# Unread identity products on TensorE in the gaps of a gated-recurrence layer

### What is the reference?

```python
params = ...                       # five bitlinear products of silu(c)
s_msa, sc_msa, g_msa, s_mlp, sc_mlp, g_mlp = split(params, 6)
mx = layernorm(x) * (1 + sc_msa) + s_msa
i = bitlinear(mx, wi, ni)
f = sigmoid(bitlinear(mx, wf, nf))
i = silu(i) * (1 - f)
o = scan(h_t = f_t * h_(t-1) + i_t)            # along the 512 tokens
g = bitlinear(mx, wg, ng)
o = rmsnorm(o, gn) * silu(g)
x = x + g_msa * bitlinear(o, wo, no_)
mlp_in = layernorm(x) * (1 + sc_mlp) + s_mlp
gate, y = split(bitlinear(mlp_in, wm1, nm1), 2)
x = x + g_mlp * bitlinear(silu(gate) * y, wm2, nm2)
```

### Which lines change?

`idle_products` multiplies bf16 constants (512 columns of `k_b`) by the identity into a bank of PSUM that holds nothing needed at that point; nobody reads the result. Fourteen blocks of 6 to 12 such products, and some waits for semaphores of VectorE, ScalarE or GpSimd ahead of them, are put into TensorE's list. All other instructions stay.

```diff
+            def idle_products(n, bk):
+
+                for _ in range(n):
+                    T.matmul(bank(bk), ident_b, k_b[:, 0:512], start=True, stop=True)
+
+            pe.wait_ge(S["masks_ready"], 1)
+            idle_products(9, 3)
+
             def input_columns(b):
...
                 if b:
                     input_columns(0)
+                else:
+                    idle_products(8, 2)
                 pe.wait_ge(S["sig_ready"], 3 * b + 1)
                 to_columns(bank(4 * b + 2), lambda t: fg[b][:, 1, t, :], S["fT_pe"])
+                if b == 0:
+                    pe.wait_ge(S["mod_copied"], 2)
+                    idle_products(6, 4)
             scanned_rows(0)
             input_columns(1)
+            idle_products(8, 4)
             scanned_rows(1)
+            idle_products(8, 1)
+            pe.wait_ge(S["o_ready"], 2)
+            idle_products(8, 1)
             for b in range(B):
                 pe.wait_ge(S["m_q"], 4 + b + 1)
...
                 rows_product(b, bank(4 * b + 2), 0, "wo", S["m_mm"])
+            idle_products(9, 1)
+            pe.wait_ge(S["ln_var"], B + 1)
+            idle_products(10, 1)
+            pe.wait_ge(S["ln_var"], B + 2)
+            idle_products(8, 1)
+            pe.wait_ge(S["mx_ready"], B + 1)
+            idle_products(10, 1)
+            pe.wait_ge(S["mx_ready"], B + 2)
+            idle_products(12, 1)
             for b in range(B):
                 pe.wait_ge(S["m_q"], 6 + b + 1)
...
+            pe.wait_ge(S["prod_ready"], B * NT)
+            idle_products(10, 0)
+            pe.wait_ge(S["uh_raw"], B * NT)
+            idle_products(6, 0)
             gated_columns(0, [0, 1, 2, 3])
             gated_columns(1, [0, 1])
             second_product(0)
             gated_columns(1, [2, 3])
+            idle_products(11, 1)
             second_product(1)
```

### What does the profiler show before the change?

How to read it: one execution, slowest core, us unless ns; L and a number is a source line. 1 busy time by engine, 2 the same in 40 slices (tenths; PEclk the granted TensorE clock), 3 DMA queues, 4 the chain that set the end, 5 groups by cost and what they waited for, 6 DMA issues and landing times.

```text
span 257.2 us, 4257 instructions
## 1 busy us (share of the span) xinstructions
PE 155.3 (60%) x1519; PEld 100.6 (39%) x1519; DVE 176.1 (68%) x484; ACT 152.1 (59%) x335; POOL 78.7 (31%) x117
## 2 busy tenths in 40 slices
PE   0220244955741310550738768799999999788985
PEld 0100133544621200310635333366556655354753
DVE  0678777899998696597686568587779787332511
ACT  2655578667864367594513751467668766785431
POOL 7225442111551313388111996011011100103210
PEclk9999999975575555595688997569999999999999
DMA  5997000000000000000000342134000000000011
GB/s 158 401 420 304 0 1 0 3 0 0 1 0 1 0 0 0 0 1 0 3 0 4 97 103 47 28 39 65 6 2 4 4 4 4 2 3 0 3 41 41
DMA packets 4490, 11.49 MB, mean 45 GB/s; under 512 B 1267, under 2 KB 2644, under 8 KB 3828
## 3 DMA queue, kind: packets, MB, share of 16 engines
q1 hardware_dynamic: 3510, 10.04, 11.6%
q0 software_dynamic: 960, 1.19, 1.8%
HBM read 8.24 MB, written 0.52 MB: 34 GB/s over the span
## 4 chain that ended last, share of the span: by engine, by line
DVE 36%; PE 34%; ACT 10%; POOL 8%; issue 5%; DMA 4%; SPq 1%; DVEq 0%; ACTq 0%
DVE negmax L1256 7%; PE ps L1598 5%; PE ps L1389 5%; POOL uh L442 4%; PE ps L1628 3%; PE ps L1634 3%; PE ps L1538 3%; DMA cw<-in_cond_w 2%; PE ps L1479 2%; ACT xhat L658 2%; DVE mx L1148 2%; PE ps L1578 2%; DVE bnst L869 2%; POOL rms L382 2%; PE ps L1372 2%
## 5 line engine op out<-in xcount | busy, mean ns | idle before, releaser
L1256 DVE TENSOR_REDUCE negmax<-ps 128x1 f32<-128x384 f32 (+3 forms) x96 | 51.4, 594 | 15.7 <-PE ps L1540 15.6
L761 ACT ACTIVATE PT<-ps 128x1024 f32<-128x1024 f32 x40 | 39.6, 1033 | 20.7 <-PE ps L1584 20.6
L1538 PE MATMUL ps<-KS,QS 48*128 48x128 bf16 (+3 forms) x128 | 31.7, 324 | 1.0 <-DVE negmax L1256 0.7
L1389 PE MATMUL ps<-k_f,u 128*128 128x128 f32 x40 | 10.0, 426 | 27.9 <-ACT u L648 23.0
L1578 PE MATMUL ps<-QS,KS 51*128 51x512 bf16 (+3 forms) x128 | 24.8, 315 | 1.6 <-DMA QS<-nmT 1.6
L1539 PE MATMUL ps<-k_b 64*128 64x128 bf16 x128 | 24.1, 230 | 0.0
L382 POOL TENSOR_TENSOR rstd<-veps,mhalf 128x4 f32<-128x4 f32 x8 | 8.1, 1014 | 45.8 <-DVE veps L876 45.8
L1540 PE MATMUL ps<-k_b 64*128 64x64 bf16 x128 | 21.5, 197 | 0.0
L1598 PE MATMUL ps<-PT,V 128*9 128x512 f32 (+3 forms) x256 | 20.0, 433 | 1.6 <-DVE attn L1266 1.6
L1389 PEld LDWEIGHTS ps<-k_f,u 128*128 128x128 f32 x40 | 7.6, 220 | 29.9 <-DVE u L1045 27.6
L382 POOL TENSOR_TENSOR rms<-vms,mhalf 128x4 f32<-128x4 f32 x10 | 10.2, 1027 | 28.4 <-DVE vms L1019 28.4
(11 more groups left out here) (209 smaller groups left out, 458.9 us busy)
## 6 DMA issues: line engine op xcount, KB each, us to landing
w<-in_wa SPq DMA_DIRECT2D x2, 1152.0 KB, 10.5
lw<-in_l_w SPq DMA_DIRECT2D x1, 1280.0 KB
brow<-in_bcast_rows SPq DMA_DIRECT2D x1, 1152.0 KB, 15.2
mw<-in_main_w SPq DMA_DIRECT2D x1, 1024.0 KB, 12.9
KS<-part POOLq DMA_DIRECT2D x12, 64.0 KB, 3.2
QS<-part SPq DMA_DIRECT2D x12, 64.0 KB
cw<-in_cond_w SPq DMA_DIRECT2D x1, 576.0 KB, 6.1
xs<-in_x SPq DMA_DIRECT2D x1, 512.0 KB, 7.7
```

Of the source, the lines that this page charges most:

```text
L761: nc.scalar.activation(PT[n % 2][:, s, :], bank(2 * (use % 2), 2), ACT.Exp).then_inc(S["p_ready"], 1)
L1256: V.tensor_reduce(negmax[n % 2][:, qt, h0:h0 + nh], bank(S_BANKS[k % 3])[:, 0:nh * w].rearrange("p (h w) -> p h w", w=w), AX.X, ALU.max, n ...
L1389: ins = T.transpose(dst[:, tok(t)], src(t), ident)
L1538: T.matmul(dst, QS[b][rows, h, tok(qt)], KS[b][rows, h, 0:w], start=True, stop=False)
```

### What were the times without the change?

| | |
|---|---|
| time, median of 3 (range) | 258.57 us (258.24 to 261.83) |
| profiled execution: time, span | 259.06 us, 257.2 us |
| busy: PE, weight loads, DVE, ACT, POOL | 155.3, 100.6, 176.1, 152.1, 78.7 us |
| chain that ended last, by engine | DVE 36%, PE 34%, ACT 10%, POOL 8%, issue 5%, DMA 4% |
| mean granted TensorE clock | 0.846 of full |

### What did the forecast say?

The prediction took the first layer as bound by a chain from VectorE and ScalarE to TensorE and back, with TensorE bursts at half clock. Returns of 6.9 us less 0.8 us gave 252.5 us, range 250.5 to 256.5 us.

### Faster or slower?

Run time went down by 0.98%.

| | before | after |
|---|---|---|
| median (range), 9 runs each | 259.02 us (258.24 to 261.83) | 256.32 us (254.32 to 257.68) |
| ratio to before, 95% interval | | 0.9902 (0.9874 to 0.9931) |
| profiled execution: time, span | 259.06, 257.2 us | 257.06, 255.2 us |
| PE busy, instructions on PE | 155.3 us, 1519 | 177.8 us, 1634 |
| mean granted TensorE clock | 0.846 | 0.947 |

Ratios compare fast runs alone; of all runs reported here one was slow, the 259.70 us that tops a range in the experiments.

A forecast was written before the change was run, and what follows sets the result against it.

The forecast's parts named there:

- That the clock would be held: TensorE in the first layer: with most blocks fitting their gaps, the clock should mostly stay at the high level.
- That unread products fit their gaps: At the high level most blocks of 8 to 12 products, 1.7 to 2.6 us, fit TensorE waits of 1.1 to 9.7 us.
- half of every low-clock piece of TensorE on the chain: First-layer chain: it gets back half of its low-clock TensorE pieces; with the later sequence's product the sum is 6.9 us.
- Near 66 us: Low-clock TensorE pieces of 2.79 and 0.87 us on the chain give 1.8 us back.
- Near 89 us: Low-clock TensorE work on the chain there gives 0.8 us back.
- Near 106 us: Low-clock TensorE pieces, 1.09 us for each batch and 0.87 us, give 1.7 us back.
- the three pieces named there: Near 106 us: 1.09 us for each batch and 0.87 us, low-clock TensorE pieces on the chain.
- Near 123 us: A low-clock TensorE piece of 3.62 us on the chain gives 1.8 us back.
- Near 134 us: The second product of the later sequence goes from 1.88 to 1.07 us, giving 0.8 us back.
- The allowance of 0.8 us: Taken off the 6.9 us sum for stretches where ScalarE ends last anyway and blocks running a little past their release.

### Why was the prediction wrong?

**That the clock would be held was right, with gaps.** The mean granted clock rose from 0.846 to 0.947. With the eight blocks behind the product with `wo` alone, the kernel took 256.11 us at full width (ratio to before 0.9874) and 258.77 us with products an eighth as wide (0.9996), so the clock returned the time, and not the waits or the order. Four transposes in these gaps took 0.63 to 0.66 us where they had taken 1.06 to 1.09 us. The gaps of the clock: one profiled execution was granted 0.50 from 73.0 to 79.5, 90.0 to 93.0, 117.5 to 120.0 and 141.0 to 144.0 us. The forecast read the clock of the kernel before as low from 54 to 109 us and as falling 1.5 to 3.5 us after a burst; its trace shows 1.00 from 72.5 to 75.5 us and a fall at about 75.6 us, 0.3 us after four transposes ended. In the changed kernel the clock fell at about 72.7 us in that execution, and eight transposes that had run at the high level (0.66 us for four) ran at the low one (1.11 and 1.12 us).

**That unread products fit their gaps was right for most.** The 12 ahead of the transposes at 105.95 us took 2.76 us, 0.23 us each, of 3.6 us. The Trainium skill, "TensorE: Matmul & The Clock Gate", section "Back-to-back issue gap", has a formula for the gap between products taken by themselves, which comes to an estimated 0.216 us for 512 columns at the high level and 0.427 us at the low one. The trace agrees: 2.76 us for these 12, and 3.19 us for seven of the block at 75.72 us at the low level, each with the tail of its last product. Two blocks met the low level and ran past their release: 8 products at about 75.5 us held the scan's rows back by 0.6 us in both profiled executions of the changed kernel, and in one of the two 16 products took 6.53 us and held the transposes of the gated rows back: the stretch from the first SiLU to the MLP's first residual took 20.10 us, and 19.14 us in the execution where they ended in time.

**The step that failed was to count half of every low-clock piece of TensorE on the chain as returned time (6.9 us).** This is the main cause of the miss. The chain names one path at each place; where another path ends almost as late, shortening the named one returns only the lead. What came back was idle time of VectorE that went away: behind the first residual its waits fell by 0.82, 1.64 and 0.81 us (2.92 to 2.10, 1.64 to none, 1.00 to 0.19), and the stretches by 0.82, 1.62 and 0.82 us. The six blocks ahead of the product with `wo` alone made the kernel no faster (259.32 us, ratio to before 1.0021, interval 0.9999 to 1.0043), and the eight behind it alone gave all of the gain (256.11 us, ratio 0.9874, interval 0.9836 to 0.9912; the whole change beside them 256.55 us). By place, in the first profiled execution of the changed kernel:

- Near 66 us, 1.8 us were forecast and none came. The burst went from 2.79 to 1.78 us and the sigmoids behind it started at 68.73 instead of 70.22 us, but VectorE worked from 63.07 to 74.6 us without a gap, in its own order, and was then idle for 0.39 us only. In a second execution, where the clock fell later, the whole stretch up to the first residual returned 0.15 us (41.69 us, 41.84 before).
- Near 89 us, 0.8 us were forecast and none came: VectorE had waited 0.18 us for that product.
- Near 106 us, 1.7 us were forecast and 0.82 came. Half of the three pieces named there (3.05 us) is 1.5 us, so the term was also added up too high. The second batch's transposes began when ScalarE had rounded its rows (a wait of 0.50 us on ScalarE in the changed kernel), so a faster first batch returned nothing; what is left is the last burst and the first product.
- Near 123 us, 1.8 us were forecast; 1.62 us came where the 16 products ended in time, and 0.66 us in the execution where they did not. With these blocks of 10 and 6 taken from the eight, the gain falls from 1.3% to 0.6% (257.45 us).
- Near 134 us, 0.8 us were forecast and 0.82 us came.

The forecast 6.9 us were thus 3.3 us at best (0.82 + 1.62 + 0.82). The allowance of 0.8 us, meant for ScalarE ending last and for blocks past their release, did not cover this. The first execution lost 0.5 us besides ahead of the first residual, where the clock fell at 72.7 us; the second lost none there. The Trainium skill, "Perfetto Trace Analysis", section "Optimization Strategy", starts from the gaps between the slices of the engine that is optimised for and asks what ends each of them. On VectorE of the kernel before, that reading gives 0.39 and 0.18 us for the two early places; the measured nothing agrees with it, and not with the halves of the chain.

**The forecast left the second layer out.** In the first profiled execution the lead was 3.02 us at 140 us (`xhat` on ScalarE at 137.88 instead of 140.90) and 1.99 us at the row maxima: TensorE had stood still for 1.73 us at 138.4 us, the clock fell at 141 us, and four transposes and four products with `picks` ran at the low level (1.06 and 1.91 us). In another execution of the same kernel it did not fall there (0.60 and 1.03 us), and the stretch from that `xhat` to the row maxima took 29.53 us instead of 30.93; before, it took 29.90 us. Six more unread products in that gap brought 255.44 us beside 256.55 us for the change; how much of this 1.1 us is theirs, and how often the clock falls there, stays open.

### What carries over to other kernels?

Before the time of a shorter piece on the chain is counted, look at the idle time of the engine that waits for it: here that idle time, and not the shortening, bounded what came back. A clock held in gaps pays only where the engine that takes the result stands still, and a filler must end in its gap at the low level too, since the clock may have fallen before it starts.

### What did the runs show of the hardware that was not expected?

The clock's falls are not fixed to places of the program. Two executions of the same changed kernel differed at two places: from 73 to 75 us one was granted 0.50 and the other 1.00, and from 141 to 144 us again. The length of the gap ahead did not decide it: TensorE had stood still for 1.80 us ahead of the first place and for 1.73 us ahead of the second in both executions.
